# First expert pass: the gate matrix becomes the loaded weight, in four column groups

### Which function is being tuned?

```python
x = x + _L1_ffn_ref(_layernorm(x, axis=-1)[None], W1, b1, Wg, bg, Wd, bd)[0]

def _L1_ffn_ref(x, W1, b1, Wg, bg, Wd, bd):      # C = 128, HID = 512, E = 8
    H = jax.nn.gelu(xf @ W1 + b1, approximate=False)
    probs = jax.nn.softmax((H @ Wg + bg) / TEMP, axis=-1)
    assign = jnp.argmax(probs, axis=-1)
    for e in range(Wd.shape[0]):
        y = H @ Wd[e] + bd[e]
        sel = (assign == e)[:, None]
        out = out + jnp.where(sel, probs[:, e:e + 1] * y, 0.0)
```

### Which lines change?

The gate matrix, eight columns for each of the four hidden blocks, is padded to 32 columns a block in `wg_wide`, and is now the loaded weight; a chunk's 512 gelu columns stream by it. Each hidden block writes 32 partitions of one PSUM bank, so four products fill four column groups of 128 partitions. ScalarE copies the 128x512 result to `l_t`, and four products with the 0/1 matrix `fold` add the four parts and turn them, so that `p_l` holds the same 128 x 4 x 8 logits as before. The order of TensorE's work in a round becomes: first layer of c+1, gate products of c, turn of c+2, ranks of c-1, small products of c. ScalarE's copy of chunk c stands before its last gelu of chunk c+1. The last weighing moves ahead of the table. As the program needs more semaphores, those of finished stages are cleared by SyncE in the recurrence and used again, those that DMAs raise are held throughout, and `to_row` of the second pass is allocated once.

```diff
+GOT = 5
+WIDE = 32
...
+    def once(self, prefix, names, ctx):
+
+        s = self.many(prefix, names, ctx)
+        self.spent += s.values()
+        return s
...
+            nc.vector.memset(k.wg_wide[:], 0.0).then_inc(s["wide"], 1)
+            nc.vector.tensor_reduce(k.fold[:], k.ident.rearrange("p (h e) -> p e h", e=WIDE), AX.X, ALU.add)
+            dve.wait_ge(s["wide"], 1)
+            nc.vector.tensor_copy(k.wg_wide[:, :, 0:E], wg.rearrange("p (h e) -> p h e", e=E))
...
+            for spent in k.spent:
+                sp.sem_clear(spent)
...
-        p_l = k.ps("c_p_l", [P, TPC, E], ctx)
-        p_rank = k.ps("c_p_rank", [P, TPC + 1, E], ctx)
-        names = ("f_ready", "ft_ready", "ft_hi", "ft_lo", "h_ready", "gelu_ready", "l_ready", "logits", "shifts", "exps",
+        l_t = [k.sb(f"c_l_t{i}", [P, TPC * P], F32, ctx) for i in range(2)]
+        p_lt = k.ps("c_p_lt", [P, TPC * P], ctx)
+        p_small = k.ps("c_p_small", [P, 2 * TPC + 1, E], ctx)
+        p_l, p_rank = p_small[:, 0:TPC, :], p_small[:, TPC:2 * TPC + 1, :]
+        names = ("f_ready", "ft_ready", "ft_hi", "ft_lo", "h_ready", "gelu_ready", "lt_ready", "lt_kept", "l_ready", "logits", "shifts", "exps",
                  "choices", "chosen", "placed", "weighed", "x_copied", "rank_ready", "to_row", "taken")
         s = {n: k.sem("c_" + n, ctx) for n in names}
-        sent = k.sem("c_sent", ctx)
+        sent = k.landed["c_sent"][0]
         block = ctx.enter_context(nc.Block())
 
         @block.tensor
@@ -1406,13 +1427,22 @@
                     nc.tensor.matmul(p_h[h][:], w_lo, hi, start=False, stop=True).then_inc(s["h_ready"], 1)
 
             def logits(c):
+
                 pe.wait_ge(s["gelu_ready"], HC * (c + 1))
+                if c > 0:
+                    pe.wait_ge(s["lt_kept"], c)
+                for h in range(HC):
+                    last = nc.tensor.matmul(p_lt[WIDE * h:WIDE * h + WIDE, :], k.wg_wide[:, h, :], hid[c % 2][:, h, :],
+                                            start=True, stop=True)
+                last.then_inc(s["lt_ready"], 1)
+
+            def logit_rows(c):
+
+                pe.wait_ge(s["lt_kept"], c + 1)
                 if c > 0:
                     pe.wait_ge(s["logits"], c)
                 for t in range(TPC):
-                    for h in range(HC):
-                        last = nc.tensor.matmul(p_l[:, t, :], hid[c % 2][:, h, P * t:P * t + P], k.wg[:, E * h:E * h + E],
-                                                start=(h == 0), stop=(h == HC - 1))
+                    last = nc.tensor.matmul(p_l[:, t, :], l_t[c % 2][:, P * t:P * t + P], k.fold[:, 0:E], start=True, stop=True)
                 last.then_inc(s["l_ready"], 1)
 
             def ranks(c):
@@ -1433,13 +1463,14 @@
             turn_rows(1)
             hidden(0)
             for c in range(CHUNKS):
-                if c + 2 < CHUNKS:
-                    turn_rows(c + 2)
                 if c + 1 < CHUNKS:
                     hidden(c + 1)
                 logits(c)
+                if c + 2 < CHUNKS:
+                    turn_rows(c + 2)
                 if c > 0:
                     ranks(c - 1)
+                logit_rows(c)
             ranks(CHUNKS - 1)
             for n in range(KEEP_WARM):
                 nc.tensor.matmul(p_h[n % HC][:], k.w1_hi[:, 0:P], f_hi[1][:], start=True, stop=True)
@@ -1454,11 +1485,19 @@
 
             def gelus(c):
                 for h in range(HC):
+                    if c > 0 and h == 3:
+                        keep(c - 1)
                     act.wait_ge(s["h_ready"], HC * c + h + 1)
                     if c > 1:
-                        act.wait_ge(s["l_ready"], c - 1)
+                        act.wait_ge(s["lt_ready"], c - 1)
                     nc.scalar.activation(hid[c % 2][:, h, :], p_h[h][:], ACT.Gelu, bias=k.b1[:, h:h + 1],
                                          scale=k.e_unit[:, 3:4]).then_inc(s["gelu_ready"], 1)
+
+            def keep(c):
+                act.wait_ge(s["lt_ready"], c + 1)
+                if c > 1:
+                    act.wait_ge(s["l_ready"], c - 1)
+                nc.scalar.copy(l_t[c % 2][:], p_lt[:]).then_inc(s["lt_kept"], 1)
 
             def exps(c):
                 act.wait_ge(s["shifts"], c + 1)
@@ -1476,6 +1515,7 @@
                     gelus(c + 1)
                 if c > 0:
                     exps(c - 1)
+            keep(CHUNKS - 1)
             exps(CHUNKS - 1)
 
...
             places(CHUNKS - 1)
+            weigh(CHUNKS - 1)
             table()
-            weigh(CHUNKS - 1)
 
...
```

More of the change, by code:

```diff
@@ L77, in __init__ @@
         self.nc, self.ctx, self.io = nc, ctx, io
+        self.spent = []
     def sb(self, name, shape, dt=F32, ctx=None):
@@ L86, in sem, with many @@
         return ctx.enter_context(self.nc.semaphore(name))
+    def many(self, prefix, names, ctx):
+        return {n: self.sem(prefix + n, ctx) for n in names}
+    def once(self, prefix, names, ctx):
+        s = self.many(prefix, names, ctx)
+        self.spent += s.values()
+        return s
 def columns(tensor, widths):
@@ L125, in adjacency @@
     return ([k.sb(f"{tag}adj{i}", [P, 2, 2 * CHUNK], I32, ctx) for i in range(ADJ)],
-            [k.sem(f"{tag}adj_in{i}", ctx) for i in range(ADJ)])
+            k.landed[tag + "adj_in"])
 def prefetch(k, sp, adj, adj_in):
@@ L142, in row_stats @@
     names = ("measured", "inverting")
-    s = {n: k.sem(tag + n, ctx) for n in names}
+    s = (k.once if tag == "ax_" else k.many)(tag, names, ctx)
     s["variance"] = k.sb(tag + "variance", [P, 2, TPC], F32, ctx)
@@ L197, in normalise_a @@
                  "inverted", "unit_ready", "t_ready", "hi_ready", "lo_ready")
-        s = {n: k.sem("a_" + n, ctx) for n in names}
+        s = k.once("a_", names, ctx)
         x_in = [k.sem(f"x_in{i}", ctx) for i in range(X_PARTS)]
@@ L733, in prepare_weights @@
         names = ("scaled", "bias", "qk", "first", "second", "squared", "columns", "rooted", "bounds", "owned",
-                 "all_ready", "e_scale")
-        s = {n: k.sem("w_" + n, ctx) for n in names}
+                 "all_ready", "e_scale", "wide")
+        s = k.once("w_", names, ctx)
         wd = k.wd[:].rearrange("p c e d -> p (c e d)")
@@ L1259, in row_maxima @@
         p_q = k.ps("m_p_q", [P, TPC * P], ctx)
-        names = ("adj_in", "adj_free", "s_free", "s_ready", "lift_set", "run_step", "turned", "top_step", "unit_ready",
+        names = ("adj_free", "s_free", "s_ready", "lift_set", "run_step", "turned", "top_step", "unit_ready",
                  "q_turned", "q_hi")
         s = {n: k.sem("m_" + n, ctx) for n in names}
+        adj_in = k.landed["m_adj_in"][0]
         block = ctx.enter_context(nc.Block())
@@ L1274, in _ @@
                     sp.wait_ge(s["adj_free"], 2 * m + 1)
-                    sp.dma_start(adj[:], k.io["adj_t"][ds(m, 1)]).then_inc(s["adj_in"], 16)
+                    sp.dma_start(adj[:], k.io["adj_t"][ds(m, 1)]).then_inc(adj_in, 16)
         @block.tensor
@@ L1325, in _ @@
                             dve.wait_ge(s["s_free"], n + 2)
-                            dve.wait_ge(s["adj_in"], 8 * (n + 2 - half))
+                            dve.wait_ge(adj_in, 8 * (n + 2 - half))
                             dve.wait_ge(s["run_step"], 2 * n + c + 1)
@@ L1499, in choose @@
                 dve.wait_ge(s["l_ready"], c + 1)
-                nc.vector.tensor_tensor(logit[:].rearrange("p t e -> p (t e)"), p_l[:].rearrange("p t e -> p (t e)"),
+                nc.vector.tensor_tensor(logit[:].rearrange("p t e -> p (t e)"), p_l.rearrange("p t e -> p (t e)"),
                                         k.bg, ALU.add).then_inc(s["logits"], 1)
@@ L1618, in _, with run_experts @@
             pool.wait_ge(sent, 16 * TPC * CHUNKS)
-def run_experts(k, order, routed):
+def run_experts(k, order, routed, to_row):
     nc = k.nc
-    RING = 5
+    RING = GOT
     with ExitStack() as ctx:
@@ L1630, in run_experts @@
         done = [k.sb(f"e_done{i}", [P, TPC, D], F32, ctx) for i in range(2)]
-        to_row = [k.sb(f"e_to_row{i}", [P, TPC], I32, ctx) for i in range(2)]
         p_ft = [k.ps(f"e_p_ft{i}", [P, TPC * P], ctx) for i in range(2)]
@@ L1636, in run_experts @@
         s = {n: k.sem("e_" + n, ctx) for n in names}
-        got_in = [k.sem(f"e_got_in{i}", ctx) for i in range(RING)]
-        stored = [k.sem(f"e_stored{i}", ctx) for i in range(2)]
+        got_in, stored = k.landed["e_got_in"], k.landed["e_stored"]
         block = ctx.enter_context(nc.Block())
@@ L1792, in experts @@
         choose_experts(k, order, routed)
-        run_experts(k, order, routed)
+        run_experts(k, order, routed, k.to_row)
 def build(nc, io):
@@ L1837, in build @@
         k.before_row = k.sb("before_row", [P, P], BF16)
+        k.wg_wide = k.sb("wg_wide", [P, HC, WIDE])
+        k.fold = k.sb("fold", [P, WIDE])
         k.kth = k.sb("kth", [P, TILES])
@@ L1845, in build @@
         k.blanked = k.sem("blanked", ctx)
```

(4 more changed lines are left out.)

### What did one profiled run look like?

The page is one execution under the profiler, slowest core; times in us unless marked ns, Lnnn a source line. Parts: engine busy times, 40 slices in busy tenths (PEclk is TensorE's granted clock), DMA queues, the critical chain, the costliest instruction groups (busy, mean ns, idle before and its releaser), DMA issues. The chain is left out here.

```text
span 1488.1 us, 28536 instructions
## 1 busy us (share of the span) xinstructions
PE 1310.0 (88%) x7975; PEld 847.7 (57%) x8035; DVE 1270.3 (85%) x2248; ACT 1117.5 (75%) x1784; POOL 791.1 (53%) x1035
## 2 busy tenths in 40 slices
PE   5599999999968999999999966899999999699596
PEld 4444444444426888888888865344444444276374
DVE  6789999999979999999999975789999999745363
ACT  5477767677738999999999945788878877474573
POOL 4134455464537999999999963123332333226154
PEclk9799999999988999999999988999999999888798
DMA  6045555555519960000000020455555555002330
GB/s 252 1 167 191 181 196 192 179 194 197 191 45 335 335 212 0 0 0 0 0 0 0 0 113 1 142 198 194 191 183 196 197 197 192 6 26 84 94 96 22
DMA packets 64680, 185.96 MB, mean 125 GB/s; under 512 B 4190, under 2 KB 46434, under 8 KB 48116
## 3 DMA queue, kind: packets, MB, share of 16 engines
q1 hardware_dynamic: 61812, 178.94, 35.4%
q0 software_dynamic: 2816, 6.37, 1.2%
HBM read 144.71 MB, written 41.09 MB: 125 GB/s over the span
## 5 line engine op out<-in xcount | busy, mean ns | idle before, releaser
L907 PE MATMUL r_p_y<-w_ffn,r_z_t 128*128 128x128 f32 x1920 | 254.1, 275 | 27.0 <-ACT r_z_t L944 23.7
L907 PEld LDWEIGHTS r_p_y<-w_ffn,r_z_t 128*128 128x128 f32 x1920 | 254.2, 193 | 6.4
L1017 POOL TENSOR_TENSOR r_stat<-r_stat,minus_half 128x4 f32<-128x4 f32 x240 | 242.4, 1010 | 18.8
L554 POOL TENSOR_TENSOR b_lo<-b_prob,b_hi 128x1024 f16<-128x1024 f32 x32 | 79.9, 2497 | 257.8 <-ACT b_hi L525 257.8
L598 DVE SCALAR_TENSOR_TENSOR b_prob<-b_adj,b_prob 128x1024 f32<-128x1024 int32 x128 | 188.0, 1472 | 25.2 <-ACT b_prob L518 25.0
L598 DVE SCALAR_TENSOR_TENSOR a_prob<-a_adj,a_prob 128x1024 f32<-128x1024 int32 x128 | 181.9, 1421 | 20.4 <-ACT a_prob L518 20.4
L518 ACT ACTIVATE b_prob<-b_p_s,shift,g_unit 128x1024 f32<-128x1024 f32 x128 | 154.1, 1204 | 53.0 <-PE b_p_s L454 52.7
L518 ACT ACTIVATE a_prob<-a_p_s 128x1024 f32<-128x1024 f32 x128 | 131.1, 1024 | 73.8 <-PE a_p_s L454 73.8
L976 DVE BATCH_NORM_STATS2 r_parts<-r_z 128x6 f32<-128x256 f32 x480 | 181.7, 420 | 1.3 <-ACT r_z L931 1.3
L554 POOL TENSOR_TENSOR a_lo<-a_prob,a_hi 128x1024 f16<-128x1024 f32 x32 | 81.5, 2547 | 181.9 <-ACT a_hi L525 181.9
L969 DVE SCALAR_TENSOR_TENSOR r_h<-r_tanh,r_p_y 128x512 f32<-128x512 f32 x240 | 164.0, 683 | 5.3 <-ACT r_tanh L927 1.6
(11 more groups left out here) (290 smaller groups left out, 3023.3 us busy)
## 6 DMA issues: line engine op xcount, KB each, us to landing
a_adj<-in_adj_t SPq DMA_DIRECT2D x64, 1024.0 KB, 4.8
b_adj<-in_adj_t SPq DMA_DIRECT2D x64, 1024.0 KB, 4.8
sorted_rows<-blank SPq DMA_DIRECT2D x7, 4160.0 KB, 32.7
e_got<-sorted_rows SPq DMA_DIRECT2D x40, 130.0 KB, 2.0
sorted_rows<-blank SPq DMA_DIRECT2D x1, 4290.0 KB, 34.4
x_rows<-in_x SPq DMA_DIRECT2D x4, 512.0 KB, 7.1
wd_raw<-in_wd SPq DMA_DIRECT2D x1, 2048.0 KB
late<-in_late SPq DMA_DIRECT2D x1, 756.0 KB
```

The lines of the kernel that those rows point to most:

```text
L554: nc.gpsimd.tensor_tensor(lo[POOL_STEP][:], prob[POOL_STEP][:], hi[POOL_STEP][:], ALU.subtract).then_inc(s["lo_pool_ready"], 1)
L907: last = nc.tensor.matmul(out[:, D * t:D * t + D], z_t[g % R][:, P * t:P * t + P], k.w_ffn[:], start=False, stop=(t == TPC - 1), skip_grou ...
L1017: nc.gpsimd.tensor_tensor(stat[g][:, 1, :], stat[g][:, 0, :], k.minus_half[:], ALU.pow)\
```

### What were the times without the change?

| what | value |
| --- | --- |
| time, median of 3 runs | 1489.34 us |
| span of the profiled execution | 1488.1 us |
| TensorE matmul busy | 1310.0 us (88%) |
| TensorE weight load busy | 847.7 us (57%) |
| VectorE busy | 1270.3 us (85%) |
| ScalarE busy | 1117.5 us (75%) |
| GpSimd busy | 791.1 us (53%) |
| gate products, line 1414, 1300 to 1488 us | 256 matmuls, 31.2 us busy |

### What was predicted before the run?

The prediction took a closed loop between TensorE and ScalarE to bound first-pass rounds, 9.8 to 12.3 us against 6.9. Its sum, 5 x 4.0 + 2.4 - 1 = 21 us more, led to 1511 us, 8 times in 10 within 1499 to 1526.

### What happened to the run time?

The kernel now needs 1.7% more time.

The changed kernel takes 1515.97 us, median of 4 runs (1513.13 to 1517.18), against 1490.61 us for the kernel before in the same session: the ratio is 1.0168, with a 95% interval of 1.0152 to 1.0184. (With the fourth run of the kernel before, 1491.87 us, its median is 1490.61 and no longer 1489.34.) The profiled execution has a span of 1513.1 us against 1488.1.

What follows compares the result with a forecast made beforehand.

Steps and rivals of the forecast that it cites:

- The main cause: First-pass rounds: the turn of c+2 behind gate products of c holds up ScalarE's cast; rounds of 9.8 to 12.3 us against 6.9.
- The loop's sum: Per first-pass round, TensorE and ScalarE steps waiting on each other in turn: 9.8 to 12.3 us against 6.9 before.
- full overlap: Gate products on TensorE: all four column groups run at once, so eight instructions of 512 columns cost 0.9 us.
- TensorE's wait for the copy: ScalarE's new copy (0.6 us) sits behind three gelus (2.1 us); TensorE waits before small products and the next first layer.
- five pay in full: Of the first expert pass's rounds, five were to pay the whole loop, 4.0 us each with 2.1 for the gate products.
- The two ends: First expert pass: the first round pays 1 to 4 us more (2.4 in the sum), the end gives back about 1.
- The mis-sized term: Gate products on TensorE, eight instructions of 512 columns: near 2.1 us if only neighbouring column groups overlap.
- the forecast's own sum: Added time over the first expert pass: 5 x 4.0 + 2.4 - 1 = 21 us, with 2.1 for the gate products.
- The term left without a number: TensorE idles over 3 us each round, so may be granted half its clock in places; adds more, no size given.
- The other side: Gate products overlap fully, turn in time, pace falls to ScalarE's 6.8 us, shorter end: 1486 us; chance of faster 0.06.
- The table load: ScalarE's step in the loop between the cast and the gelus, put in at 1.3 us a round.

### Why was the prediction right, and where its sum was not?

The prediction was slower, 1511 us within 1499 to 1526, and the kernel took 1515.97 us against 1490.61 before.

**The main cause was named rightly: the turn of the rows behind the gate products.** In the changed order TensorE turns chunk c+2 only after the gate products of chunk c, and ScalarE takes the cast of that turn before the gelus of c+1, so ScalarE stands still until TensorE has finished and then TensorE until ScalarE has. With the turn alone put back in front of the first layer, and all else as changed, the kernel took 1482.37 us, 34 us less than the change and 9 us less than the kernel before. With the late turn alone in the old kernel it took 1519.68 us, 29 us more than before. In a round of the changed kernel ScalarE waits 6.4 us for the turn and TensorE 4.25 us for ScalarE's copy.

**The loop's sum was right for full overlap; where the loop closes was seen only in part.** The forecast loop (small products, first layer, gate products, turn, cast, table load, three gelus, copy) came to 9.8 us for gate products of 0.9. In a kernel in which TensorE runs 18 unused products a round while it waits for the copy, which held most rounds at the full clock, three of the four rounds with all these terms measured 9.8 us. It was forecast that TensorE's wait for the copy closes the loop. It does in the change, but it isn't needed: with the copy moved ahead of the gelus (1494.88 us for the kernel) the round was still 7.7 us at full clock, and with the old gate products and no copy 12.7 (some 10.2 at full clock, an estimate), against 6.9 before, because each block of the first layer has one PSUM buffer and waits for the gelu that reads it. That second closing was not in the forecast. Also, the first two rounds have no table load in the loop (8.4 us with TensorE kept busy), so four rounds and not five pay in full. The two ends came out as put in: 1 to 4 us more were forecast for the first round and some 1 us back at the end, and the first round took 3.0 us more (11.3 against 8.2), the last interval between gate products 1.1 less (2.9 against 4.0).

**The mis-sized term was the gate products: 2.1 us were put in, 1.0 was measured.** The forecast took about the middle between one after the other (3.5) and all four column groups at once (0.9). Eight instructions of 512 columns ran in 0.99 us in four groups, and in 3.55 us when all were sent to one group, a kernel that took 1534.3 us. With 1.0 in place of 2.1 the forecast's own sum, 21 us, would have been some 15 (5 x 3.0 + 1.3 - 1). Two small slips are in the sum: its terms give 12.4 us a round and not 12.3 with 3.5 for the gate products, and with 2.1 they give 11.0, which is 4.1 and not 4.0 over the 6.9 before, 22 us in all.

The TensorE: Matmul & The Clock Gate page of the Trainium skill, section Measured speedup vs the span model, gives 2.38 times for three column tiles of 512 columns. The two runs here agree in kind and show 3.6 times (3.55 / 0.99) for four, with f32.

**The term left without a number was the clock, and it was nearly as large as the loop.** "May be granted half its clock in places" was written, and nothing added. The trace shows granted clocks of 0.51 to 0.55 of 2.4 GHz in the stretches after most idle ones, where the small products and the first layer took 6.5 to 6.9 us instead of 3.6. Filling the idle stretches took 12.5 us off the kernel (1503.44 us), so the six rounds' 29.6 us over before (71.8 against 42.3) split into 15.5 for the loop and 14.0 for the clock, with one round that was still at half the clock in part counted to the loop. Against the clock's 14 us that were left out stand 6 to 7 us too many for the gate products, some more for the fifth full round, and a first pass that began 3.0 us earlier than before for a reason that no run shows. That the total came within 5 us of the forecast's owes much to these errors on both sides: in part it is luck.

**The other side did not come about, but its price was near.** It was that the turn is in time after all and the kernel takes 1486 us. With the turn in time it took 1482.4: the round fell to ScalarE's own 6.6 us, and the first two rounds, without table loads, to 5.8.

**The table load** was taken at 1.3 us from the trace. The ScalarE: Activation LUTs page of the Trainium skill, section What ACT_TABLE_LOAD costs, states some 1283 ns and then a drain of about 1380 more for each switch. The load agrees (1.28 us); the drain shows nowhere in the loop, where the load starts 0.02 us after the cast ends and the gelu 1.29 us after the load does. By that total the loop would be about 11.2 us at full clock, an estimate from the page's figure, and not the 9.8 that was measured.

Not settled: why the clock came back sooner in some rounds than in others. In two of the six stretches behind an idle one, once after 2.8 us and once after 4.2 us without work, its mean was 0.68 over 5.3 us, in the other four 0.51 to 0.55 over 6.5 to 6.9 us; and one round of the kernel with the unused products fell to 0.68 with only 1.3 us of idleness ahead of it. With the copy moved ahead of the gelus three of six first layers fell to 0.61, though TensorE had waited only 0.8 us in one of these rounds and 0.8 and 1.1 us in the other two, and two more first layers behind the same 0.8 and 1.1 us kept 1.00.

### What carries over to other kernels?

Before an instruction is moved in one engine's queue, follow what the other engine takes in its own order behind it: a small operation (here 0.5 us of transposes) that stands first in another engine's queue decides when all of that engine's round begins. Single buffers turn such a delay into a loop even where no new wait is written, so look for the operand or PSUM bank that has only one copy. And price a new idle stretch of TensorE twice, once for its length and once for the stretch behind it at half the clock: waits of 2.8 to 4.3 us a round cost both here, while in the kernel with the turn put back waits of 0.3 to 1.0 us a round left the granted clock at 1.00.

### What did the runs show of the hardware?

- Four groups of 32 output partitions run side by side for f32 too, with the full 128 rows of contraction in each: 0.99 us for eight instructions of 512 columns, 3.55 us in one group, both at full clock.
- The load of a 128x32 f32 weight takes a median of 0.11 us, that of the 128x128 f32 weights in the old gate products 0.19 us. From the tile view of the changed kernel (duration ns min/median/max, first and last start us, forms):

```profile
L1435 PEld LDWEIGHTS c_p_lt<-c_hid,wg_wide x64: 106/109/154, 1308.4 to 1383.2; 128*32 128x32 f32 x64
L1435 PE MATMUL c_p_lt<-c_hid,wg_wide x64: 592/605/742, 1308.4 to 1383.6; 128*32 128x512 f32 x64
```

- Each product there lasts 0.6 us while eight of them fill 1.1, so their intervals overlap several deep.
- 18 unused products of 384 columns (3.1 us a round) made the program 12.5 us faster than leaving TensorE idle there (1503.44 against 1515.97 us).
